# Tokens turned by DMA instead of on TensorE, with the second normalisation factor applied after the projections

## The diff under test

Group 0 is still transposed on TensorE, but only once. For the other seven groups ScalarE and GpSimd make the float16 head and tail of the normalised tokens in `x16`, tokens on the partitions, and two DMAs that transpose put them into `f_head` and `f_tail`. `xn2` and its transposes are gone: the projections multiply the tokens that were normalised once, and the second factor is multiplied in as the results leave PSUM. For V, whose tokens are on the partitions, it is the scale of ScalarE's activation. For Q and K, whose tokens are the columns, it goes through DRAM to a row spread over all partitions (`r2_row`), and VectorE multiplies by it; ScalarE then adds the bias twice, once for the float32 value and once for the float16 head, and GpSimd subtracts for the tail. The bias products of K and V are made of weight rows that VectorE first multiplies by `ln_b` and sums over the four chunks, so that TensorE does four one-column matmuls for a matrix instead of sixteen. In DRAM the tokens for the feed-forward part lie in blocks of 128 tokens by chunk, and the second block reads them so. `store_second_scale(0)` and `load_second_scale(0)` stand around the load of group 1 at the start, and `weigh_rows(K)` runs on VectorE ahead of group 0, `weigh_rows(V)` after item 3 of group 0.

```diff
-AFTER = 2
+AFTER = 4
 RING = 4
 GROUPS = B * CH
 
 
 def group_units(g):
 
-    if g == 0:
-        return [("x", 0, "a", j) for j in range(JT)] + [("x", 0, "f", j) for j in range(JT)]
-    return [("x", g, part, j) for j in range(JT) for part in ("f", "a")]
+    return [("x", g, j) for j in range(JT)]
+
+
+def turned(g):
+
+    return 32 * ((g + g % 2) // 2)
...
-            turns += [("b", K, 0), ("b", K, 1)]
+            turns.append(("b", K, 0))
         if i == 4:
             turns.append(("g", V))
-        if i == 5:
-            turns += [("b", V, 0), ("b", V, 1)]
-        if 4 <= i < 8:
-            turns.append(group_units(0)[i])
-        if i >= 8:
-            turns += group_units(1)[2 * (i - 8):2 * (i - 7)]
-    elif g + 1 < GROUPS and 0 <= i - AFTER < 2 * JT:
-        turns.append(group_units(g + 1)[i - AFTER])
...
+                def store_second_scale(g):
+                    sp.wait_ge(s_r2, g + 1)
+                    sp.dma_start(r2_dram[g].rearrange("(j p) -> p j", p=P), r2[:, g % 2], allow_slow_non_contiguous=True).then_inc(st_r2, 16)
+
+                def load_second_scale(g):
+                    sp.wait_ge(st_r2, 16 * (g + 1))
+                    if g >= 2:
+                        sp.wait_ge(s_pa, QK_PER * (g - 1))
+                    sp.dma_start(r2_row[:, g % 2], r2_dram[g].rearrange("(a n) -> a n", a=1).to_broadcast([P, G])).then_inc(ld_r2, 16)
+
+                def turn_tokens(g):
+
+                    u = g % 2
+                    sp.wait_ge(s_xt, JT * g)
+                    if g >= 2:
+                        sp.wait_ge(s_pj, PJ_PER * (g - 1))
+                        sp.wait_ge(st_xf[u], 64 * (g // 2))
+                    for part, to in enumerate((f_head, f_tail)):
+                        sp.dma_start(to[:, u].rearrange("p j k n -> p (j k) n"), x16[:, part].rearrange("p j d -> p (j d)"),
+                                     transpose=True).then_inc(ld_f[u], 16)
...
+                        if i == 4 and g + 1 < GROUPS:
+                            store_second_scale(g + 1)
+                        if i == 6 and g + 1 < GROUPS:
+                            load_second_scale(g + 1)
...
                     if g == 0:
                         store_xf(0)
+                    if g + 1 < GROUPS:
+                        turn_tokens(g + 1)
                     for j in range(JT):
-                        sp.wait_ge(s_pa, PJ_PER * g + QK_PER + j + 1)
+                        sp.wait_ge(s_va, JT * g + j + 1)
                         sp.dma_start(v_dram[u, it * JT + j], v32[:, j]).then_inc(st_v[j], 16)
...
-                    for j in range(JT):
-                        pool.wait_ge(s_xn, JT * g + j + 1)
-                        if g:
-                            pool.wait_ge(s_tp, AT["x", g - 1, "a", j] + 1)
-                        nc.gpsimd.tensor_scalar(xn2[:, j], xn[:, j], r2[:, j:j + 1], 1.0, ALU.mult, ALU.mult).then_inc(s_xn2, 1)
+                    nc.gpsimd.tensor_scalar(r2_v[:, g % 2], r2[:, g % 2], V_SHIFT, 1.0, ALU.mult, ALU.mult).then_inc(s_r2v, 1)
...
-                        pool.wait_ge(s_pa, PJ_PER * g + i + 1)
+                        pool.wait_ge(s_ph, n + 1)
                         if n >= RING:
                             pool.wait_ge(st_qk[i % RING], 32 * (n // RING))
-                        nc.gpsimd.tensor_scalar(qk_head[:, i % RING], qk32[:, i % RING], 1.0, 0.0, ALU.mult, ALU.add).then_inc(s_ph, 1)
-                    if g == 0:
-                        spread_again(1)
+                        nc.gpsimd.tensor_tensor(qk_tail[:, i % RING], qk32[:, i % RING], qk_head[:, i % RING], ALU.subtract).then_inc(s_pt, 1)
+                        if g + 1 < GROUPS and 0 <= i - AFTER < JT:
+                            j = i - AFTER
+                            pool.wait_ge(s_xh, JT * g + j + 1)
+                            nc.gpsimd.tensor_tensor(x16[:, 1, j], xn[:, j], x16[:, 0, j], ALU.subtract).then_inc(s_xt, 1)
...
-                            nc.scalar.activation(qk32[:, i % RING], pjs[:, i % RING], ACT.Identity, scale=kept["unscale"][:, m:m + 1],
-                                                 bias=qk_bias[:, m, mt:mt + 1]).then_inc(s_pa, 1)
+                                act.wait_ge(s_tr, OTHER["b", m, 1 if m == Q else 0] + 1)
+                            nc.scalar.activation(qk32[:, i % RING], qk_wide[:, i % RING], ACT.Identity,
+                                                 bias=qk_bias[:, m, mt:mt + 1])
+                            nc.scalar.activation(qk_head[:, i % RING], qk_wide[:, i % RING], ACT.Identity,
+                                                 bias=qk_bias[:, m, mt:mt + 1]).then_inc(s_ph, 1)
                         else:
+                            act.wait_ge(s_pj, PJ_PER * g + i + 1)
+                            act.wait_ge(s_r2v, g + 1)
                             if g:
                                 act.wait_ge(st_v[i - QK_PER], 16 * g)
-                            nc.scalar.activation(v32[:, i - QK_PER], pjs[:, i % RING], ACT.Copy, scale=V_SHIFT).then_inc(s_pa, 1)
+                            nc.scalar.activation(v32[:, i - QK_PER], pjs[:, i % RING], ACT.Identity,
+                                                 scale=r2_v[:, g % 2, i - QK_PER:i - QK_PER + 1]).then_inc(s_va, 1)
...
+                        if g + 1 < GROUPS and 0 <= i - AFTER < JT:
+                            j = i - AFTER
+                            act.wait_ge(s_xn, JT * (g + 1) + j + 1)
+                            if g:
+                                act.wait_ge(ld_f[g % 2], turned(g))
+                            nc.scalar.activation(x16[:, 0, j], xn[:, j], ACT.Copy).then_inc(s_xh, 1)
...
+                def weigh_rows(m):
+
+                    dve.wait_ge(ld_w[m], 16)
+                    for k in range(KT):
+                        if k == 0:
+                            nc.vector.tensor_scalar(spread_rows[m], raw[:, m, k], vecs[:, 1, k:k + 1], None, ALU.mult).then_inc(s_spread, 1)
+                        else:
+                            dve.wait_ge(s_spread, KT * (m - K) + k)
+                            nc.vector.scalar_tensor_tensor(spread_rows[m], raw[:, m, k], vecs[:, 1, k:k + 1], spread_rows[m],
+                                                           ALU.mult, ALU.add).then_inc(s_spread, 1)
...
-                def qk_split(g, i):
-                    dve.wait_ge(s_ph, QK_PER * g + i + 1)
-                    nc.vector.tensor_tensor(qk_tail[:, i % RING], qk32[:, i % RING], qk_head[:, i % RING], ALU.subtract).then_inc(s_pt, 1)
+                def evacuate(g, i):
+
+                    n = QK_PER * g + i
+                    dve.wait_ge(s_pj, PJ_PER * g + i + 1)
+                    if i == 0:
+                        dve.wait_ge(ld_r2, 16 * (g + 1))
+                    if n >= RING:
+                        dve.wait_ge(s_ph, n + 1 - RING)
+                    m = i // KT
+                    nc.vector.scalar_tensor_tensor(qk_wide[:, i % RING], pjs[:, i % RING], kept["unscale"][:, m:m + 1], r2_row[:, g % 2],
+                                                   ALU.mult, ALU.mult).then_inc(s_pa, 1)
...
+                def bias_of_sums(m):
+
+                    pe.wait_ge(s_spread, KT * (m - K + 1))
+                    bank = turn(("b", m, 0))
+                    for mt in range(KT):
+                        last = nc.tensor.matmul(bank[:, mt:mt + 1], spread_rows[m][:, mt * P:(mt + 1) * P], ones[:, 0:1], start=True, stop=True)
+                    last.then_inc(s_tp, 1)
...
-                    a_units = max(UNIT[t] for t in group_units(g) if t[2] == "a") + 1
-                    if i == 0:
-                        pe.wait_ge(s_th, a_units)
+                    if i == 0 and g:
+                        pe.wait_ge(ld_f[u], turned(g))
+                    if i == 0 and g == 0:
+                        pe.wait_ge(s_th, JT)
+                    to = pjs[:, i % RING].rearrange("p (j n) -> p j n", j=JT) if m < V else pjs[:, i % RING]
                     ws = slice(mt * P, (mt + 1) * P)
                     for part in range(3):
-                        if i == 0 and part == 1:
-                            pe.wait_ge(s_tt, a_units)
+                        if i == 0 and g == 0 and part == 1:
+                            pe.wait_ge(s_tt, JT)
                         for k in range(KT):
                             if g == 0 and mt == 0 and part == 0:
                                 pe.wait_ge(s_wh, m * KT + k + 1)
                             if g == 0 and mt == 0 and part == 2:
                                 pe.wait_ge(s_wt, m * KT + k + 1)
-                            a, w = a_tail if part == 1 else a_head, w_tail if part == 2 else w_head
-                            pair = (w[:, m, k, ws], a[:, u, k]) if m < V else (a[:, u, k, ws], w[:, m, k])
-                            last = nc.tensor.matmul(pjs[:, i % RING], *pair, start=(part == 0 and k == 0), stop=(part == 2 and k == KT - 1))
```

(76 more changed lines are left out.)

48 lines of the change are left out of this document (28 added, 20 removed).

## The program it belongs to

```python
x  = L0_attn_X
xn = _layernorm(x)                      # first normalisation, plain
# inside the attention: normalised a second time
mu  = mean(xn); var = mean(square(xn - mu))
Xn  = (xn - mu) * rsqrt(var + EPS) * ln_g + ln_b
Q, K, V = heads(Xn @ Wq + bq), heads(Xn @ Wk + bk), heads(Xn @ Wv + bv)
A   = softmax(causal(Q @ K.T / sqrt(32)))
s   = heads_joined(A @ V) @ Wo + bo
h   = square(relu(xn @ ternary(w_fc).T))     # feed-forward on the tokens normalised once
g   = silu(h @ ternary(w_proj).T)
out = x + s * g
```

## Baseline

| what | value |
|---|---|
| median of 3 executions | 1648.32 us (1648.27 to 1649.44) |
| the profiled execution | 1651.32 us |
| its span, first to last instruction | 1649.5 us |
| busy: TensorE / VectorE / ScalarE / GpSimd | 97% / 70% / 57% / 64% |
| mean granted TensorE clock | 0.985 of full speed |
| projection matmuls (L752) | 22.4 us to about 353 us |
| chain that ended last, by engine | PE 60%, POOL 13%, DVE 3% |

### Its profile

How to read it: one execution, slowest core, us unless ns; L and a number is a source line. 1 busy time by engine, 2 the same in 40 slices (tenths; PEclk the granted TensorE clock), 3 DMA queues, 4 the chain that set the end, 5 groups by cost and what they waited for, 6 DMA issues and landing times.

```text
span 1649.5 us, 28806 instructions
## 1 busy us (share of the span) xinstructions
PE 1592.3 (97%) x10801; PEld 737.0 (45%) x10801; DVE 1160.2 (70%) x2493; ACT 938.4 (57%) x1941; POOL 1056.0 (64%) x551
## 2 busy tenths in 40 slices
PE   6899998989999999999999999999999999998998
PEld 4555554534344444444444444444444444443433
DVE  6574545559877877877687778777776777675657
ACT  4355333326575666668576766665665657565640
POOL 2123335106894999499679949895989599985200
PEclk9899999989999999999999999999999999999999
DMA  5455453351013101310321032114213322211225
GB/s 200 150 154 189 137 186 105 122 160 40 33 30 103 36 30 39 78 43 24 88 58 36 14 103 94 62 48 133 68 55 94 87 81 68 77 40 65 84 83 179
DMA packets 118307, 143.44 MB, mean 87 GB/s; under 512 B 8580, under 2 KB 84376, under 8 KB 118168
## 3 DMA queue, kind: packets, MB, share of 16 engines
q1 hardware_dynamic: 118168, 141.60, 27.7%
HBM read 83.63 MB, written 57.67 MB: 86 GB/s over the span
## 4 chain that ended last, share of the span: by engine, by line
PE 60%; POOL 13%; DVE 3%; issue 2%; ACT 0%; DMA 0%; SPq 0%; POOLq 0%; DVEq 0%; ACTq 0%
PE o_ps L1176 13%; PE mx_ps L108 12%; PE st_ps L1140 12%; POOL acc L1370 11%; PE ff_ps L1241 7%; PE ff_ps L1225 6%; PE mx_ps L1194 4%; PE mx_ps L1210 4%; PE st_ps L1143 2%; PE mx_ps L1190 1%; DVE mx L118 1%; DVE den L1444 1%; POOL o L1381 1%; POOL s_tl L1376 0%; DVE acc L1475 0%
## 5 line engine op out<-in xcount | busy, mean ns | idle before, releaser
L1302 ACT ACTIVATE w<-st_ps 128x512 f32<-128x512 f32 (+1 forms) x1152 | 596.1, 571 | 383.4 <-PE st_ps L1140 212.1
L1370 POOL TENSOR_TENSOR acc<-acc,w 128x2048 f32<-128x2048 f32 x142 | 643.2, 4530 | 5.7
L118 DVE TENSOR_REDUCE mx<-mx_ps 128x1 f32<-128x512 f32 x752 | 502.8, 685 | 132.3 <-PE mx_ps L108 124.4
L108 PE MATMUL mx_ps<-kb,qc 96*128 96x512 f16 (+2 forms) x1232 | 423.0, 353 | 6.2 <-PEq L259 5.2
L1140 PE MATMUL st_ps<-qc,kb 98*128 98x512 f16 (+3 forms) x1280 | 355.7, 351 | 8.4 <-ACT w L1302 8.0
L1176 PE MATMUL o_ps<-w,vq 128*32 128x512 f32 (+3 forms) x2560 | 294.9, 542 | 0.0
L116 DVE CUSTOM_DVE_ANT_0 mx_ps<-mx_ps,mask_qk 128x128 f32<-128x128 f32 x480 | 235.8, 495 | 56.2 <-PE mx_ps L108 53.5
L1376 POOL TENSOR_TENSOR s_tl<-q,s_hd 128x256 f16<-128x256 f32 x160 | 111.6, 700 | 223.1 <-ACT s_hd L1331 223.0
L108 PEld LDWEIGHTS mx_ps<-kb,qc 96*128 96x128 f16 x1232 | 117.7, 97 | 216.3 <-DVE mx L118 68.3
L1140 PEld LDWEIGHTS st_ps<-qc,kb 98*128 98x128 f16 x1280 | 118.6, 99 | 163.4 <-ACT w L1302 91.3
L1225 PE MATMUL ff_ps<-xf,fc_T 128*128 128x256 f16 x1280 | 188.9, 272 | 0.0
(11 more groups left out here) (155 smaller groups left out, 1844.3 us busy)
## 6 DMA issues: line engine op xcount, KB each, us to landing
xin<-in_L_attn_X SPq DMA_DIRECT2D x8, 1024.0 KB, 6.9
qk_split<-qk_head SPq DMA_DIRECT2D x64, 128.0 KB
qk_split<-qk_tail SPq DMA_DIRECT2D x64, 128.0 KB
v_split<-v SPq DMA_DIRECT2D x32, 256.0 KB, 4.1
qc<-qk_split SPq DMA_DIRECT2D x32, 256.0 KB, 3.9
vq<-v_split SPq DMA_DIRECT2D x16, 512.0 KB, 5.2
xf<-xf_split SPq DMA_DIRECT2D x16, 512.0 KB, 3.7
gate<-g SPq DMA_DIRECT2D x32, 256.0 KB, 2.1
```

The lines of the kernel that those rows point to most:

```text
L108: return nc.tensor.matmul(bank[:, 0:w], q[0:96, h, i * P:(i + 1) * P], k[0:96, h, 0:w], start=True, stop=True)
L118: return nc.vector.tensor_reduce(mx[:, k % 2, c, JT * h + i:JT * h + i + 1], bank[:, 0:w], AX.X, ALU.max)
L1302: nc.scalar.activation(w32[:, n % W_RING, h, 0:cols], st_ps[:, (HQ * n + h) % 3, 0:cols], ACT.Exp, scale=SCALE).then_inc(s_exp, 1)
L1370: nc.gpsimd.tensor_tensor(acc[:], first[:], w32[:, n % W_RING], ALU.add).then_inc(s_add, 1)
```

## Measured

The kernel now needs 3.0% more time.

The changed kernel takes 1700.28 us (median of 4, 1698.8 to 1702.12) against 1648.88 us before on the same chip: a ratio of 1.0301, 95% interval 1.0288 to 1.0314. It is 3% slower, 51.4 us, where 11 us less were forecast, and lies above the range.

The account below looks back on a forecast made before the run. TensorE was taken to bound the front block: -32 us of its work, +17 of waits for turning, +3 of lower clock, +1 on VectorE, net -11, giving 1637 us, range 1613 to 1685 us.

Parts of the forecast that it names:

- TensorE bounds the front block, and transposes and bias products taken from it shorten it: Front block: TensorE busy all 40 us from 180 to 220 us; work leaving it shortens the kernel unless a new wait appears.
- all 32 us on the path: Front block, TensorE: 26 us from 60 of 64 transposition units plus 6 us from K and V bias products, all saved.
- the forecast's prices: TensorE: 0.44 us a transposition unit; 0.134 us a bias record of K and V, 64 falling to 16, 6 us.
- The turning has 6 us of room after the last tail: Group ends: last tail ready some 4 us after item 7, turned tokens needed 10.4 us after it, leaving 6 us.
- The turning takes 8 to 9 us: Two transposing DMAs moving 1 MB a group: 3.3 us at plain rate, estimated 8 to 9 with queued stores and short elements.
- the 17 forecast: TensorE's waits for turned tokens: about 2.5 us at each of seven groups, 17 us.
- 3 us for a lower clock: TensorE after the new waits: about 3 us more for lower clock, as 0.83 was seen from 340 to 380 us.
- 1 us for the start on VectorE: Kernel start: VectorE's extra products cost perhaps 1 us.
- The other side: Strongest way to lose: transposing DMAs take 15 us or more, waits total 63 us, about 1683 us; chance of slower 0.34.

## Afterwards

### Why the prediction was wrong

The main cause of the 51.4 us: the tokens of a group are sent through a DMA when TensorE has no items left to cover it. TensorE stands 76.7 us in seven waits for them, about 11 us a group. With the turning alone put back on TensorE the kernel took 1661.44 us instead of 1700.28. The second cause is the row of second factors, stored to DRAM in 512 pieces of 4 bytes a group in the same queue. Without that trip, the row filled with ones, the kernel took 1673.48 us, and the waits for the tokens were 55.8 us; with the trip kept and the pieces made 128 of 16 bytes, 1678.03 us. Without either cause it took 1641.68 us, 7.9 us less than the 1649.58 us of the kernel before beside it.

**TensorE bounds the front block, and transposes and bias products taken from it shorten it.** Right as far as the work goes: TensorE's busy time fell from 1592.3 to 1567.7 us although the same 1152 projection matmuls took longer at a lower clock, and an item still takes 2.59 us. But the forecast booked all 32 us on the path. With the turning on TensorE, without the round trip, 32 transposition units and the bias products are gone, 14 + 6 = 20 us by the forecast's prices (the bias products gave 4.7 us of their 6 in the changed kernel), and 7.9 us were measured. There the items' new chain (VectorE, then ScalarE twice, then GpSimd, then the store) makes ScalarE wait 15.1 us for landed stores and TensorE 5.1 us for normalised tokens. The share of each in the missing 12 us was not separated.

**The turning has 6 us of room after the last tail.** This is the step that failed. The forecast put the last tail 4 us after the eighth item and 6 us ahead of TensorE's end. In the trace it is ready only 2.4 us ahead of it on the average, and SyncE takes 2.4 us more to come to the turning. The room was nil on the average, from 6.8 us in one group to 6.3 us too late in another. It had been counted from durations of engines, without the queue that SyncE serves in order, without ScalarE's wait for landed stores (26.3 us) and without other work beside it: in the first turned group the turning stood 10.7 us behind other stores, and in the second two subtractions on GpSimd took 3.73 us each instead of 1.16. Leaving out the factor's trip gave back 2.3 us of room a group, so the larger part was missing without it too.

**The turning takes 8 to 9 us.** Too short, but by little: issue to matmul was 10.9 us. The waits were 76.7 us in place of the 17 forecast: two thirds of the gap of about 8.5 us a group come from the missing room, a third from the duration. That the DMA transposes is the smaller part of it: with plain copies of the same bytes the waits were still 69.0 us and the kernel took 1691.01 us, 9.3 us less. The Trainium skill says in Advanced Engine Details and Errata, section X-Bar Transpose (TRN2), that such DMAs are as fast as regular ones; here issue to matmul went from 9.2 us with copies to 10.9 us with transposes, so the trace comes near to that for the landing, but not for the issue on SyncE (0.5 to 2.8 us for the copy of a group's heads, 4.4 to 8.7 us for the transpose).

**The factor's way through DRAM had no price in the forecast.** It costs 26.8 us beside the DMA turning and 19.8 us without it. Its 2 KB took 10.4 us to land in pieces of 4 bytes and 4.9 us in pieces of 16. What stands behind it in the queue is held too: ScalarE waited 26.3 us for landed stores of Q and K with it and 4.0 us without. That is also why making and issuing the turning some three items earlier gained 3.7 us with the round trip (1696.61 us) and 27.4 us without it (1646.09 us): the turning was issued 10.7 us after the last tail was ready with the trip, 3.7 us without. In the former run a 128 KB store of Q and K, issued in 0.50 us as a rule, took SyncE 5.64 to 8.53 us six times; one took 6.50 us in the latter, so the small pieces don't explain all of these. The Trainium skill, in DMA: Bandwidth & Descriptors, section Specifications, asks for at least 512 bytes a transfer for full rate. Both layouts here lie far below that, and no run varies the size near 512 bytes; the trace agrees only in that the larger pieces landed sooner.

**3 us for a lower clock.** Under-sized. The 1152 projection matmuls were busy 305.0 us before and 318.0 us after (sum of their groups up to 410 us), 13 us for the same work. From 180 to 220 us the granted clock was 0.91 of the upper level of 2.4 GHz where it had been 1.00, and the matmuls after a 13.80 us wait took 1.86 us for four instead of 1.03. The first four took 1.86 or 1.87 us after each of the seven waits.

**1 us for the start on VectorE.** TensorE waits 5.4 us for the rows weighed by VectorE, one time; group 0 nevertheless ends sooner, its last V tile leaving PSUM at 71.5 us instead of 80.5. The loss comes after it, ahead of the last projection matmul, which ends 51.6 us later than before.

**The other side: turning of 15 us or more, waits of 9 us a group, 1683 us.** The forecast named waits for a turning of 15 us as the way to lose. The waits came, 11 us a group, but the turning took 10.9 us and not 15: it was asked for late. With the second cause missing from the sum the range ended at 1685 us, below the 1700.28 measured.

### What to carry to other kernels

Work moved from a full engine to a DMA costs again what it saves, or more, unless the engine has other work for the whole time from the last producer to the landing: count that room from the trace as it will be, with the place of the issue in the queue, and count some 11 us for half-megabyte pairs behind other traffic, not bytes over rate. A transfer of 2 KB can take longer to land than one of 512 KB (10.4 us against 8.6): lay small vectors out so that each partition writes one piece. Keeping them, or the turning, in a queue apart from the stores that other engines wait for is the next thing to try; no run here did. Test two changes of one queue crossed, since either can hide what the other gives: the earlier turning gained 3.7 us with the trip and 27.4 us without it.

### What was not expected of the hardware

- A store of 2 KB in 512 pieces of 4 bytes landed after 10.4 us, in 128 pieces of 16 bytes after 4.9 us, and with the former ScalarE waited 26.3 us for stores in the same queue, with the latter 4.0 us.
- Issuing an ordinary store of 128 KB can hold the issuing engine itself: up to 8.53 us, against 0.50 us as a rule. That came most often behind the store in small pieces, but one of 6.50 us came in a kernel without it.
- A transposing DMA of 512 KB makes 2064 packets under 512 bytes more than a plain copy of the same bytes (28896 for fourteen).
- Issuing a transposing DMA of 512 KB held SyncE between 4.36 and 8.67 us for the heads and 2.0 to 2.2 us for the tails; a plain copy of the tails took 0.5 to 0.7 us.
